# A perceiver block on eight cores: bias rows spread by TensorE, first attention's values in column halves, and the loads in another order

## The chip, the cores and the metric

One Trainium2 chip, eight cores, all running the same program on different batches. Each core has TensorE (PE, matmuls), VectorE (DVE), ScalarE (ACT), GpSimd (POOL) and SyncE (SP, which issues every DMA here). The batch is split over the cores: 16 batches of 64 queries, two per core, so one core holds 128 query tokens. Nothing is exchanged between cores. The metric is the device time of the slowest core, in microseconds (us).

## The reference, cut to what matters

```python
def xattn(q_in, kv, Wq, bq, Wk, bk, Wv, bv, Wo, bo):      # 16 heads of 32, 64 queries, 512 keys
    q, k, v = heads(q_in @ Wq + bq), heads(kv @ Wk + bk), heads(kv @ Wv + bv)
    attn = softmax(clip(q @ k.T / sqrt(32), -1e4, 1e4))
    attn = where(any(isnan(attn)), 1 / Nkv, attn)          # over ALL batches, not the core's own
    return (attn @ v) @ Wo + bo
def attn(x, w_qkv, w_out, b_out, gamma, beta):             # 32 heads of 32, 64 tokens
    q, k, v = heads(x @ w_qkv)
    out = softmax(q @ k.T / sqrt(32)) @ v @ w_out + b_out
    return (out - mean(out)) / sqrt(var(out) + eps) * gamma + beta
def ffn(x, W_fc, b_fc, A_fc, B_fc, W_proj, b_proj, A_proj, B_proj):
    # W is rounded to 8 bits by one scale per matrix: scale = max|W| / 127
    h = x @ quant(W_fc).T + b_fc + 2 * (x @ A_fc.T) @ B_fc.T
    return gelu(h) @ quant(W_proj).T + b_proj + 2 * (gelu(h) @ A_proj.T) @ B_proj.T
x = x + xattn(layernorm(x), ctx, ...)     # x: 16 x 64 x 512, ctx: 16 x 512 x 384
x = x + attn(layernorm(x), ...)
x = x + ffn(layernorm(x), ...)            # 512 -> 2048 -> 512
```

## The kernel before

Every engine's program is written out by hand, with semaphores; there is no scheduler. The order of the statements is the order on the engine. All loads are issued by SP from one queue, and the transfers run on the core's 16 DMA engines.

The stages, in order of time:

- **Keys, values and first attention.** `UNITS` is the list of 16 units: for batch 0 four key units and four value units, then the same for batch 1. A unit is nine 128x512 matmuls (three products of high and low parts for each of three chunks). The first six units come early; the others stand one by one beside the 16 steps `n` of the first attention (a step is a pair of heads). In step `n` PE runs `scores(n + 1)`, one unit, `turn_probs(n - 1)` (a transposition) and `weighted_values(n - 2)`; DVE takes the maximum and clamps; ACT takes the exponential, and copies of units.
- **The looks at the rest.** The reference replaces the attention everywhere if any value of any batch is NaN, so each core reads the other cores' inputs too. They are 14 tiles of 896 KB, `rest`, in a ring of `RING = 6` buffers, and each is read once by ACT (`see_rest`) or, in pairs, by DVE (`BY_VECTOR`). The tables `SEEN_BESIDE_BY_ACT` and `SEEN_BESIDE_BY_DVE` say beside which step. A load into a buffer waits until its last tile was seen (`seen`).
- **Second attention.** `piece(0)` to `piece(3)` make queries and keys from `wqkv`, `lscores` the scores, `values` the values, `lweighted` the weighted values, `project_latents` the projection by `wout` into `y2_banks`.
- **Scales of the ffn's weights.** DVE takes the largest magnitude of `wfc_raw` in four parts (`fc_part`) and of `wpj_raw` in four (`pj_part`). `whole_max(w)` joins them in one column per partition, `turn_maxima(w)` is a matmul on PE that spreads them, `scales(w)` finishes the scale. Then ACT and POOL round the weights (`fc_round`, `pj_round`, `fc_whole`).
- **Ffn.** `hidden`, Gelu, `project`, and the result is stored in two halves.

PE works with its operands' order fixed, so a wait in its program stops everything behind it. `keep_warm(n)` is `n` matmuls of ones without use, which fill waits.

The bias rows `bo`, `gamma`, `beta` and `b_proj` are loaded by DMAs that write the same 2 KB row to all 128 partitions (256 KB each). `b_out` is one row, multiplied by a row of ones.

Two places which the change moves, as the kernel before has them:

```python
        UNITS = [(kind, b, u) for b in range(B) for kind in ("keys", "values") for u in range(DC)]
        SEEN_BESIDE_BY_ACT = {1: (2,), 2: (3,), 3: (4,), 4: (5,), 6: (8,), 7: (9,), 8: (12,), 9: (13,)}
        SEEN_BESIDE_BY_DVE = {0: 0, 6: 6, 8: 10}
```

## Time and profile before

| what | value |
|---|---|
| time, median of 2 runs | 167.36 us (166.94 to 167.77) |
| time of the profiled execution | 166.65 us |
| its span, first to last instruction of the slowest core (core 0) | 164.9 us |
| spans of the eight cores | 159.3 to 164.9 us |
| PE busy | 152.0 us (92%) |
| DVE, ACT, POOL busy | 117.8, 97.1, 25.4 us |
| loaded from HBM per core | 37.33 MB, 228 GB/s over the span |

The profiled execution's own time lies 1.75 us above its span. A busy share is an average over stages with different limits: PE counts as busy in `keep_warm` too, and whether PE, a DMA or DVE sets the pace has to be read stage by stage.

### The profile page before, as it was taken

The page shows a single profiled execution, that of the slowest core. Times are in us where ns is not written, and L with a number is a line of the kernel's source. Part 1 is how long each engine was busy: PE and PEld are TensorE (multiplying, and loading weights), DVE is VectorE, ACT ScalarE, POOL GpSimd, SP SyncE. Part 2 cuts the span into 40 slices and gives each one's busy share as a digit, 9 for nine tenths or more (in the row PEclk, how much of TensorE's full clock was granted, in tenths as well). Part 3 has the DMA queues.
Part 4 walks back from the last instruction along what each step waited for, and adds up shares of the span by engine and source line. Part 5 has one row for each costly group of instructions (what it writes and reads, how often), then busy time and mean ns, then how long its engine had stood idle before and what let it go on. Part 6 is the DMA issues. An engine that isn't in the chain of part 4 may idle for free.

```text
span 164.9 us, 2800 instructions; the slowest of 8 cores (159.3 to 164.9 us)
## 1 busy us (share of the span) xinstructions
PE 152.0 (92%) x1074; PEld 126.8 (77%) x1074; DVE 117.8 (71%) x216; ACT 97.1 (59%) x173; POOL 25.4 (15%) x29
## 2 busy tenths in 40 slices
PE   7479999799999999599999999998999979899993
PEld 7357797588888888457798899995658769788992
DVE  0357679899888998364574637679948889999543
ACT  3264879669999771874551111114789987893500
POOL 8201000000000300000000070000744511740000
PEclk9956999999999999959999999999999999999999
DMA  4799999954999999999999999999999600000001
GB/s 91 177 316 321 301 339 340 329 209 157 287 264 314 330 348 290 317 308 352 342 330 205 246 294 302 324 312 206 213 331 385 204 8 0 0 4 0 0 0 64
DMA packets 9454, 37.76 MB, mean 229 GB/s; under 512 B 929, under 2 KB 2465, under 8 KB 7682
## 3 DMA queue, kind: packets, MB, share of 16 engines
q1 hardware_dynamic: 9442, 37.60, 74.2%
q8 instruction: 8, 0.13, 0.3%
q14 instruction: 4, 0.03, 0.1%
HBM read 37.33 MB, written 0.26 MB: 228 GB/s over the span
## 4 chain that ended last, share of the span: by engine, by line
PE 39%; DMA 27%; DVE 13%; ACT 11%; SPq 4%; issue 4%; POOL 0%; DVEq 0%
DMA wpj_raw<-wpj_dram 14%; DMA wq<-wq_dram 8%; PE banks L1199 5%; DMA rest<-rest_dram 5%; PE banks L1176 5%; ACT rest L415 4%; PE banks L1070 4%; PE banks L989 4%; PE banks L943 3%; DVE absmax L781 3%; ACT keys L423 3%; PE banks L928 2%; PE banks L956 2%; PE banks L1017 2%; PE banks L1003 2%
## 5 line engine op out<-in xcount | busy, mean ns | idle before, releaser
L989 PE MATMUL banks<-vals,probsT 128*128 128x66 f32 x128 | 17.0, 276 | 0.0
L943 PE MATMUL banks<-ones 128*128 128x128 f32 x106 | 15.5, 303 | 1.0 <-DVE ones L632 1.0
L989 PEld LDWEIGHTS banks<-vals,probsT 128*128 128x128 f32 x128 | 16.4, 201 | 0.0
L415 ACT ACTIVATE rest<-rest 128x1792 f32<-128x1792 f32 x8 | 13.6, 1703 | 3.9 <-DMA rest<-rest_dram 3.8
L943 PEld LDWEIGHTS banks<-ones 128*128 128x128 f32 x106 | 14.7, 215 | 1.4 <-DVE ones L632 1.0
L1070 PE MATMUL banks<-xnT,wqkv 128*128 128x128 f32 x128 | 14.7, 276 | 0.0
L663 DVE TENSOR_REDUCE rawmax<-banks 128x1 f32<-128x512 f32 x16 | 11.0, 690 | 4.9 <-PE banks L971 4.7
L1070 PEld LDWEIGHTS banks<-xnT,wqkv 128*128 128x128 f32 x128 | 14.4, 192 | 0.1
L928 PE MATMUL banks<-cth,wkh 128*128 128x512 f32 x24 | 11.0, 459 | 3.3 <-DVE ctl L612 3.3
L620 DVE SCALAR_TENSOR_TENSOR keys<-banks,col_biases,keys 64x512 fp32r<-64x512 f32 x16 | 12.0, 750 | 2.6 <-ACT keys L423 2.2
L781 DVE TENSOR_REDUCE absmax<-wfc_raw 128x1 f32<-128x2048 f32 x4 | 9.1, 2286 | 5.8 <-DMA wfc_raw<-wfc_dram 5.8
L423 ACT ACTIVATE keys<-banks,col_biases 64x512 fp32r<-64x512 f32 x16 | 10.9, 679 | 3.3 <-PE banks L928 3.1
L367 POOL TENSOR_TENSOR rstd<-variance,power 128x1 f32<-128x1 f32 x4 | 3.3, 818 | 54.4 <-DVE variance L598 54.4
L437 ACT ACTIVATE probs<-banks,negmax 128x512 f32<-128x512 f32 x16 | 10.9, 680 | 0.1
L970 PE MATMUL banks<-keys,q_high 128*128 128x512 f32 x16 | 7.7, 478 | 3.2 <-ACT probs L437 2.0
L928 PE MATMUL banks<-cth,wkl 128*128 128x512 f32 x24 | 10.6, 440 | 0.0
L781 DVE TENSOR_REDUCE absmax<-wpj_raw 128x1 f32<-128x2048 f32 x4 | 9.1, 2284 | 2.0 <-DMA wpj_raw<-wpj_dram 2.0
L928 PE MATMUL banks<-ctl,wkh 128*128 128x512 f32 x24 | 10.3, 431 | 0.0
L672 DVE TENSOR_SCALAR probs<-probs,bounds 128x512 f32<-128x512 f32 x16 | 8.2, 511 | 2.9 <-ACT probs L437 2.9
L978 PE MATMUL banks<-ident,probs 128*128 128x128 f32 x64 | 9.7, 275 | 0.0
L928 PE MATMUL banks<-wvh,ctl 128*128 128x512 f32 x24 | 9.4, 391 | 0.0
L928 PE MATMUL banks<-wvl,cth 128*128 128x512 f32 x24 | 9.4, 391 | 0.0
(175 smaller groups left out, 344.4 us busy)
## 6 DMA issues: line engine op xcount, KB each, us to landing
rest<-rest_dram SPq DMA_DIRECT2D x14, 896.0 KB, 15.3
wqkv<-wqkv_dram SPq DMA_DIRECT2D x6, 1024.0 KB, 14.6
wfc_raw<-wfc_dram SPq DMA_DIRECT2D x4, 1024.0 KB, 28.1
wpj_raw<-wpj_dram SPq DMA_DIRECT2D x4, 1024.0 KB, 20.4
wout<-wout_dram SPq DMA_DIRECT2D x1, 2048.0 KB, 35.0
wq<-wq_dram SPq DMA_DIRECT2D x1, 1024.0 KB, 12.5
wo<-wo_dram SPq DMA_DIRECT2D x1, 1024.0 KB, 15.5
ctx_raw<-ctx_dram SPq DMA_DIRECT2D x3, 256.0 KB, 6.0
```

The costliest lines, as they stand in the source:

```text
L415: act.activation(rest[(i + 2) % RING][:], rest[(i + 2) % RING][:], ACT.Copy, scale=0.0, accum_out=nansum[:, B * PAIRS + k - 1:B * PAIRS + ...
L423: act.activation(keys[b][own(e), 2 * u + e, :], unit_bank(w)[own(e), :], ACT.Identity, bias=bk[own(e), u:u + 1]).then_inc(k_high, 1)
L437: act.activation(probs[n % 2][:], S_ps[n % 2][:], ACT.Exp, bias=negmax[n % 2][:], accum_out=nansum[:, n:n + 1]).then_inc(exp_done, 1)
L620: dve.scalar_tensor_tensor(keys[b][own(1 - e), 2 * u + e, :], unit_bank(w)[own(e), :], bk[own(e), u:u + 1], keys[b][own(e), 2 * u + e, :]. ...
L663: dve.tensor_reduce(rawmax[n % 2][:], S_ps[n % 2][:], X, ALU.max, negate=True).then_inc(rawmax_ready, 1)
L781: dve.tensor_reduce(absmax[:, w, i:i + 1], raw, axes, ALU.max, apply_absolute_value=True).then_inc(part_seen, 1)
L928: mm = pe.matmul(unit_bank(w)[:], l, r, start=(k == 0), stop=(k == len(ops) - 1))
L943: pe.matmul(bank[:, 0:P], ones[:], ones[:], start=True, stop=True)
L978: mm = pe.transpose(T_ps[n % 2][:, c * P:(c + 1) * P], probs[n % 2][:, c * P:(c + 1) * P], ident[:])
L989: mm = pe.matmul(O_ps[g % 2][:, (j % 4) * 2 * VW:(j % 4 + 1) * 2 * VW], probsT[n % 2][:, c * P:(c + 1) * P], pair, start=(c == 0), stop=(c ...
L1070: mm = pe.matmul((S_ps + T_ps)[k][:, m * P:(m + 1) * P], wqkv[:, PIECES[k], c, m * P:(m + 1) * P], xnT[:, c, :], start=(c == 0), stop=(c = ...
L1176: pe.matmul((U + S_ps)[k][:], part[:, c, :], wfc[:, c, k * BANK:(k + 1) * BANK], start=(c == 0 and n == 0), stop=False)
```

## The change

- **Loads.** `wo` (1 MB) is no longer loaded in the middle of the `rest` tiles, but after the last piece of `wqkv`. `wout` (2 MB) is loaded before `wfc` and not after it, and `wpj` ahead of `b_fc`. The four broadcast rows (1 MB in all) are no longer loaded; the rows come as four single rows in `row_biases` (8 KB), and `b_proj` is folded into the rows of the low-rank part.
- **Rows.** TensorE spreads `gamma` and `beta` by a matmul with a row of ones into PSUM, ACT copies them to SBUF, and `bo` and `b_out` are added by a matmul that opens the accumulation. Some `keep_warm` matmuls go (12 to 4, 5 to 4, 2 to 1).
- **Column halves.** In `weighted_values` each head has a matmul of its own: 64 columns of weights, 33 moving columns, output in the lower or upper 64 partitions; eight matmuls a step instead of four.
- **Looks at the rest.** DVE takes four pairs (0, 2, 6, 10) and ACT six tiles; the steps beside which they stand are new. ACT makes all 16 copies of the transposed probabilities, of which DVE made the first ten.
- **Units.** For batch 1 key and value units alternate. The low part of batch 1's context is made by POOL in three pieces, not by DVE in one. The mean's product is made of two fast matmuls instead of one fp32 matmul.
- **Order in the second attention.** `turn_maxima(0)` stands before `lscores(0)` and `piece(3)`, and no longer after `piece(3)`. `turn_maxima(1)` stands in the first half of `project_latents`, not in the second. DVE runs `scales(0)` before `lmaximum(0)`, and one `pj_part` earlier.

On SP, in the stretch of the `rest` tiles, the ring's first reloads stand like this before the change (`seen_by_dve` and `seen_by_act` are the semaphores that count looks):

```order
L315 DMA rest_101<-rest_dram 128x1792 [waits seen_by_dve]
L315 DMA rest_102<-rest_dram 128x1792 [waits seen_by_dve]
L315 DMA rest_103<-rest_dram 128x1792 [waits seen_by_act]
L317 DMA wo<-wo_dram 128x2048
L318 DMA bo_rows<-bo_dram 128x512
L315 DMA rest_104<-rest_dram 128x1792 [waits seen_by_act]
L315 DMA rest_99<-rest_dram 128x1792 [waits seen_by_act]
```

and like this after it:

```order
L312 DMA rest_101<-rest_dram 128x1792 [waits seen_by_dve]
L312 DMA rest_102<-rest_dram 128x1792 [waits seen_by_dve]
L312 DMA rest_103<-rest_dram 128x1792 [waits seen_by_dve]
L312 DMA rest_104<-rest_dram 128x1792 [waits seen_by_dve]
L312 DMA rest_99<-rest_dram 128x1792 [waits seen_by_act]
L312 DMA rest_100<-rest_dram 128x1792 [waits seen_by_act]
```

The third and fourth reload now wait for DVE's second look, and `wo` and `bo_rows` are gone from between them. Further on in SP's queue, from the last pieces of `wqkv`, the order before is:

```order
L324 DMA wqkv<-wqkv_dram 128x2048 [waits seen_by_dve,seen_by_act] x3
L327 DMA bout_row<-b_out_dram 1x512 [waits q_ready]
L329 DMA gamma_rows<-gamma_dram 128x512
L329 DMA beta_rows<-beta_dram 128x512
L329 DMA b_proj_rows<-b_proj_dram 128x512
L330 DMA aT_raw<-aT_dram 128x320
L334 DMA wfc_raw<-wfc_dram 128x2048 [waits unit_ready]
L334 DMA wfc_raw<-wfc_dram 128x2048 x3
L337 DMA wout<-wout_dram 128x4096 [waits scores_ready]
L339 DMA bfc_raw<-b_fc_dram 96x2048 [waits piece_ready]
L341 DMA wpj_raw<-wpj_dram 128x4x512 x4
```

and after:

```order
L317 DMA wqkv<-wqkv_dram 128x2048 [waits seen_by_dve,seen_by_act] x3
L319 DMA wo<-wo_dram 128x2048
L321 DMA wout<-wout_dram 128x4096 [waits scores_ready]
L323 DMA aT_raw<-aT_dram 128x320 [waits q_ready]
L327 DMA wfc_raw<-wfc_dram 128x2048 [waits unit_ready]
L327 DMA wfc_raw<-wfc_dram 128x2048 x3
L332 DMA wpj_raw<-wpj_dram 128x4x512 [waits uniform_turned,scores_ready]
L332 DMA wpj_raw<-wpj_dram 128x4x512 x3
L334 DMA bfc_raw<-b_fc_dram 96x2048 [waits piece_ready]
```

`wo` and `wout`, 3 MB together, now stand between `wqkv` and `wfc`. On PE, from the third piece of the second attention, the order before is (L1070 pieces, L1096 scores, L1102 the spreading of the maxima, L1078 values):

```order
L1070 MATMUL banks<-xnT,wqkv 128x128 [waits wqkv_loaded0]
L1070 MATMUL banks<-xnT,wqkv 128x128 x15
L1096 MATMUL banks<-qkT 64x64 [waits piece_copied]
L1096 MATMUL banks<-qkT 64x64 x31
L1070 MATMUL banks<-xnT,wqkv 128x128 [waits wqkv_loaded1]
L1070 MATMUL banks<-xnT,wqkv 128x128 x15
L1102 MATMUL banks<-spread_max,ones 128x128 [waits max_spread]
L1078 MATMUL banks<-wqkv,xnT 128x512 [waits piece_copied,wqkv_loaded2]
```

and after:

```order
L1064 MATMUL banks<-xnT,wqkv 128x128 [waits wqkv_loaded0]
L1064 MATMUL banks<-xnT,wqkv 128x128 x15
L1098 MATMUL banks<-spread_max,ones 128x128 [waits max_spread,piece_copied]
L1092 MATMUL banks<-qkT 64x64 [waits rows_copied,piece_copied]
L1092 MATMUL banks<-qkT 64x64 x31
L1064 MATMUL banks<-xnT,wqkv 128x128 [waits wqkv_loaded1]
L1064 MATMUL banks<-xnT,wqkv 128x128 x15
L1072 MATMUL banks<-wqkv,xnT 128x512 [waits piece_copied,wqkv_loaded2]
```

The matmul that waits for the maxima of all of `wfc` now has the scores, the fourth piece and all that follows behind it.

The diff, cut to its core:

```diff
-BY_VECTOR = (0, 6, 10)
+BY_VECTOR = (0, 2, 6, 10)
-        UNITS = [(kind, b, u) for b in range(B) for kind in ("keys", "values") for u in range(DC)]
+        UNITS = [(kind, 0, u) for kind in ("keys", "values") for u in range(DC)]
+        UNITS += [(kind, 1, u) for u in range(DC) for kind in ("keys", "values")]
-        SEEN_BESIDE_BY_DVE = {0: 0, 6: 6, 8: 10}
+        SEEN_BESIDE_BY_ACT = {2: 4, 4: 5, 6: 8, 7: 9, 9: 12, 10: 13}
+        SEEN_BESIDE_BY_DVE = {1: 0, 3: 2, 5: 6, 7: 10}
...
             sp.dma_start(ctx_raw[1][:], a["ctx"][:, 1]).then_inc(ctx1_loaded, DMA)
+            sp.dma_start(row_biases[0:P:LR, :], a["rows"]).then_inc(rows_loaded, DMA)
...
-                if i == 8:
-                    sp.dma_start(wo[:], a["wo"]).then_inc(wo_loaded, DMA)
-                    sp.dma_start(bo_rows[:], a["bo"].partition_broadcast(P)).then_inc(bo_loaded, DMA)
...
+            sp.dma_start(wo[:], a["wo"]).then_inc(wo_loaded, DMA)
+            sp.wait_ge(scores_ready, PAIRS)
+            sp.dma_start(wout[:], a["wout"]).then_inc(wout_loaded, DMA)
             sp.wait_ge(q_ready, 1)
-            for n, t in (("gamma", gamma_rows), ("beta", beta_rows), ("b_proj", bproj_rows)):
-                sp.dma_start(t[:], a[n].partition_broadcast(P)).then_inc(rows_loaded, DMA)
...
             for c in range(CC):
+                pool.wait_ge(ctx_high, CC + c + 1)
+                pool.tensor_tensor(ctl[1][:, c, :], ctx_raw[1][:, c, :], cth[1][:, c, :].bitcast(F32), ALU.subtract).then_inc(ctx1_low, 1)
...
                 for c in range(SC):
-                    mm = pe.matmul(O_ps[g % 2][:, (j % 4) * 2 * VW:(j % 4 + 1) * 2 * VW], probsT[n % 2][:, c * P:(c + 1) * P], pair,
-                                   start=(c == 0), stop=(c == SC - 1))
+                    for e in range(2):
+                        head = vals[b][:, c].rearrange("p (g e j) d -> p g j e d", g=2, e=2)[:, j // 4, j % 4, e]
+                        mm = pe.matmul(O_ps[g % 2][own(e), (j % 4) * VW:(j % 4 + 1) * VW], probsT[n % 2][:, c * P + e * Q:c * P + (e + 1) * Q], head,
+                                       start=(c == 0), stop=(c == SC - 1))
...
+            for half in range(2):
+                pe.matmul(y_banks[half][:, 0:D // 2], ones[LR:LR + 1, :], bo_row[:, half * D // 2:(half + 1) * D // 2], start=True, stop=False)
+
             pe.wait_ge(wo_loaded, DMA)
...
-            keep_warm(12)
+            for i, row in enumerate((gamma_row, beta_row)):
+                pe.matmul(U[i][:], ones[LR * (2 + i):LR * (2 + i) + 1, :], row, start=True, stop=True).then_inc(rows_spread, 1)
+            keep_warm(4)
...
-                        if half == 1 and g == G - 2:
+                        if half == 0 and g == G - 2:
                             turn_maxima(1)
...
             piece(2)
+            pe.wait_ge(piece_copied, 2)
+            turn_maxima(0)
             lscores(0)
             piece(3)
-            turn_maxima(0)
```

## Rows read from the trace of the kernel before

**Rows 1.** The page: granted PE clock and DMA share, tenths in 40 slices of 4.1 us

```profile
PEclk9956999999999999959999999999999999999999
DMA  4799999954999999999999999999999600000001
```

**Rows 2.** The chain that ended last: start, length, what

```profile
105.99 23.75 DMA wpj_raw<-wpj_dram
...
132.81 2.21 DVE absmax L781
```

**Rows 3.** SP's issues in order of time: start, length, what

```profile
36.79 0.80 SPq L315 DMA_DIRECT2D rest<-rest_dram  x2
71.81 0.40 SPq L324 DMA_DIRECT2D wqkv<-wqkv_dram  x1
83.25 2.82 SPq L337 DMA_DIRECT2D wout<-wout_dram  x1
```

**Rows 4.** The last two of these issues: size, us from issue to landing

```profile
wqkv<-wqkv_dram SPq DMA_DIRECT2D x1, 1024.0 KB, 17.4
wout<-wout_dram SPq DMA_DIRECT2D x1, 2048.0 KB, 35.0
```

**Rows 5.** DVE: first look at rest, then maxima of wfc, idle before in brackets

```profile
34.73 2.02 DVE L630 SCALAR_TENSOR_TENSOR rest<-rest,rest 128x1792 f32<-128x1792 f32 x1
...
99.75 2.29 DVE L781 TENSOR_REDUCE absmax<-wfc_raw 128x1 f32<-128x2048 f32 x1 [3.13 <-DMA wfc_raw<-wfc_dram]
...
109.33 2.29 DVE L781 TENSOR_REDUCE absmax<-wfc_raw 128x1 f32<-128x2048 f32 x1 [1.00 <-DMA wfc_raw<-wfc_dram]
...
111.85 0.29 DVE L801 TENSOR_SCALAR spread_max<-ident,wmax 128x128 f32<-128x128 f32 x1
```

**Rows 6.** Windows of core 0: the last three columns are PEclk, DMA share, GB/s

```profile
36.00:38.00 2.00, 2.00 (x12) 1.69 (x11) 1.97 (x5) 1.98 (x2) 0.00 (x0) 1.00 0.03 11
38.00:40.00 2.00, 2.00 (x17) 1.78 (x15) 1.86 (x5) 1.98 (x7) 0.00 (x0) 1.00 0.40 104
...
70.00:74.00 4.00, 4.00 (x16) 2.31 (x15) 2.62 (x7) 3.06 (x8) 0.00 (x0) 0.57 0.98 307
...
122.00:128.00 6.00, 6.00 (x60) 4.54 (x59) 4.77 (x6) 5.21 (x9) 3.22 (x3) 1.00 1.05 386
```

**Rows 7.** The same view of core 1

```profile
38.00:40.00 2.00, 2.00 (x17) 1.87 (x15) 1.80 (x5) 1.95 (x5) 0.00 (x0) 1.00 1.01 419
```

**Rows 8.** ACT's looks at rest: the page's group, with the mean ns of one

```profile
L415 ACT ACTIVATE rest<-rest 128x1792 f32<-128x1792 f32 x8 | 13.6, 1703 | 3.9 <-DMA rest<-rest_dram 3.8
```

**Rows 9.** PE in order of time, 40 to 137 us

```profile
40.05 0.48 PE L970 MATMUL banks<-keys,q_high 128*128 128x512 f32 x1
...
43.93 0.47 PE L970 MATMUL banks<-keys,q_high 128*128 128x512 f32 x1
...
69.34 0.47 PE L970 MATMUL banks<-keys,q_high 128*128 128x512 f32 x1 [2.03 <-ACT probs L437]
...
74.83 1.00 PE L989 MATMUL banks<-vals,probsT 128*128 128x66 f32 x8
...
89.36 1.10 PE L1017 MATMUL banks<-wo,at 128*128 128x256 f32 x4 [0.18 <-DVE at L703]
...
96.82 10.90 PE L1070 MATMUL banks<-xnT,wqkv 128*128 128x128 f32 x96
107.65 1.06 PE L1096 MATMUL banks<-qkT 32*64 32x64 f32 x64
...
115.13 1.24 PE L1096 MATMUL banks<-qkT 32*64 32x64 f32 x64 [0.70 <-DVE allmax L805]
...
122.58 1.15 PE L1121 MATMUL banks<-lprobsT,lvals 128*64 128x64 f32 x32
...
135.57 0.49 PE L1102 MATMUL banks<-spread_max,ones 128*128 128x128 f32 x2 [0.95 <-DVE spread_max L801]
135.90 1.03 PE L1141 MATMUL banks<-wout,louts 128*128 128x256 f32 x4
```

More of the change, by code:

```diff
@@ L95, in perceiver @@
         xnT = place("xnT", [P, DC, TOK])
-        bo_rows = place("bo_rows", [P, D])
+        row_biases = place("row_biases", [P, D])
+        bout_row, bo_row, gamma_row, beta_row = (row_biases[LR * i:LR * i + 1, :] for i in range(4))
         col_biases = place("col_biases", [P, 3, DC])
@@ L124, in perceiver @@
         rows_of = Arena(nc, mid_at, mid_at + 8 * 1024)
-        gamma_rows, beta_rows, bproj_rows = (rows_of.place(f"{n}_rows", [P, D]) for n in ("gamma", "beta", "b_proj"))
-        bout_row = rows_of.place("bout_row", [1, D])
+        gamma_rows, beta_rows = (rows_of.place(f"{n}_rows", [P, D]) for n in ("gamma", "beta"))
         ring = Arena(nc, mid_at + 16 * 1024, mid_to)
@@ L336, in _ @@
             sp.wait_ge(scores_ready, B * PAIRS)
-            sp.dma_start(wout[:], a["wout"]).then_inc(wout_loaded, DMA)
+            sp.wait_ge(uniform_turned, 1)
+            for i in range(4):
+                sp.dma_start(wpj_raw[:, 4 * i:4 * i + 4, 0:D], a["wpj"][:, 4 * i:4 * i + 4, :]).then_inc(wpj_loaded[i], DMA)
             sp.wait_ge(piece_ready, 2)
             sp.dma_start(bfc_raw[:], a["b_fc"]).then_inc(bfc_loaded, DMA)
-            for i in range(4):
-                sp.dma_start(wpj_raw[:, 4 * i:4 * i + 4, 0:D], a["wpj"][:, 4 * i:4 * i + 4, :]).then_inc(wpj_loaded[i], DMA)
             sp.wait_ge(piece_ready, 6)
@@ L369, in _ @@
             invert_deviation(0)
-            pool.wait_ge(bo_loaded, DMA)
-            pool.wait_ge(xn_ready, 2)
-            pool.tensor_tensor(resid[:], resid[:], bo_rows[:], ALU.add).then_inc(x_biased, 1)
+            for c in range(CC):
+                pool.wait_ge(ctx_high, CC + c + 1)
+                pool.tensor_tensor(ctl[1][:, c, :], ctx_raw[1][:, c, :], cth[1][:, c, :].bitcast(F32), ALU.subtract).then_inc(ctx1_low, 1)
             invert_deviation(1)
@@ L549, in _, with high_rows @@
             copy_lturned(3)
-            fc_round(2, (1,))
+            act.wait_ge(bfc_loaded, DMA)
+            def high_rows(half):
+                act.copy(b_fc[:, half * F // 2:(half + 1) * F // 2], bfc_raw[:, half * F // 2:(half + 1) * F // 2]).then_inc(bfc_high, 1)
+            high_rows(0)
             take_louts(1)
-            fc_round(3)
-            act.wait_ge(bfc_loaded, DMA)
-            for half in range(2):
-                act.copy(b_fc[:, half * F // 2:(half + 1) * F // 2], bfc_raw[:, half * F // 2:(half + 1) * F // 2]).then_inc(bfc_high, 1)
+            high_rows(1)
             act.wait_ge(bpj_loaded, DMA)
@@ L828, in _ @@
             lmaximum(3)
+            pj_part(0)
             lsum(2)
             lsum(3)
-            for i in range(3):
+            for i in range(1, 4):
                 pj_part(i)
+            whole_max(1)
             dve.wait_ge(a_high, 2)
@@ L843, in _ @@
             moments_of_halves(2)
-            dve.wait_ge(rows_loaded, 4 * DMA)
+            dve.wait_ge(rows_copied, 1)
             for half in range(2):
@@ L1086, in lscores @@
                 pe.wait_ge(piece_copied, 2 * half + 2)
+                if not half:
+                    pe.wait_ge(rows_copied, 2)
                 if half:
@@ L1247 @@
     "x": (P, D), "ctx": (P, B, CC, S), "rest": (P, RESTS * REST), "wk": (P, CC, D), "wv": (P, CC, D), "wq": (P, DC, D), "wo": (P, DC, D),
-    "col_biases": (P, 3, DC), "bo": (D,), "b_out": (D,), "gamma": (D,), "beta": (D,), "b_proj": (D,),
+    "col_biases": (P, 3, DC), "rows": (4, D),
     "wqkv": (P, 6, DC, BANK), "wout": (P, G, D), "wfc": (P, DC, F), "wpj": (P, FT, D),
@@ L1294 @@
                                                      columns(by_pair_group(np.asarray(L0_xattn_bv)))], axis=1)),
-        "bo": np.asarray(L0_xattn_bo), "b_out": np.asarray(L0_attn_b_out), "gamma": np.asarray(L0_attn_ln_gamma),
-        "beta": np.asarray(L0_attn_ln_beta), "b_proj": np.asarray(L0_ffn_b_proj),
+        "rows": np.stack([np.asarray(v) for v in (L0_attn_b_out, L0_xattn_bo, L0_attn_ln_gamma, L0_attn_ln_beta)]),
         "wqkv": pieces(np.asarray(L0_attn_w_qkv)),
```

140 lines of the change are left out of this document (63 added, 77 removed).

## The prediction

> **What bounds the kernel now.** The page comes first: PE is busy for 92% of the span, but the DMA engines are busy in nearly every slice up to 131 us and idle after it, but for a hole of two slices near 35 us [rows 1]. So there are three candidates for the pace up to 131 us, and the chain that ended last decides among them for its last part: a transfer of wpj, then DVE's maximum of its last part, ending at 135.0 us [rows 2]. From there on the chain is compute (the second attention's normalisation, the ffn) for 164.9 - 135.0 = 29.9 us. PE is close behind: it waited only 0.95 us for the spread of wpj's maxima and had one group of four matmuls to do after it, until 136.9 [rows 9]. So two chains end together there, one of loads and maxima, and one of PE: the pieces from 96.8, scores, values, projection. A change that shortens only one of them gains next to nothing, and one that makes PE wait for a load loses the whole wait.
>
> PE's own order gives its fixed distances. From the start of the scores (107.65) to the end of the projection (136.9) are 29.3 us; of this 0.70 and 0.95 are waits [rows 9].
>
> **Part 1, the ring of rest tiles.** In the kernel before DVE's first look ends at 36.75 and SP reloads at once [rows 3, 5]. Data flows again at about 39.4: 11 GB/s until 38 us, 104 GB/s until 40 us [rows 6], so 2.6 us lie between issue and flow. After the change the first look stands one step later, but DVE no longer makes the context's low part before it; I take 0.8 us later (bounds 0 and a whole step of 43.93 - 40.05 = 3.9 us [rows 9]). The second look, for which the third and fourth reload now wait, stands two steps behind the first. ACT's look of step 2 (1.7 us [rows 8]) comes before the exponential that DVE needs, so I add 1.2 us: 37.6 + 7.8 + 1.2 = 46.6. In between the DMA engines have two tiles, 1.84 MB, at 307 GB/s [rows 6] 6.0 us: from 40.2 to 46.2. The next data flows at 46.6 + 2.6 = 49.2. That is a second hole of 3.0 us where wo was loaded before, and with the 0.8 a loss of 3.8 us. Every later load stands in the same queue, and so does PE's operand wo.
>
> **Part 2, when wo lands.** The last piece of wqkv landed at 71.81 + 17.4 = 89.2 [rows 3, 4]. Everything that was loaded before it (wo among it) but bo's 0.26 MB, 0.85 us at the same rate, is now loaded before wo lands. So wo lands at 89.2 - 0.85 + 3.8 = 92.2 if the hole is lost whole, at 88.4 if not at all. I take two thirds of it, 91.0, since a neighbour moved 419 GB/s while this core moved 104 [rows 6, 7], and 386 GB/s are seen here when others had ended [rows 6]: what one core leaves idle another can use, and a part returns.
>
> PE comes to wo long before. It loses the stall of 2.03 us at 69.3 [rows 9] (the tile for which ACT waited lands no later, since wo and bo are out of its way) and with it the low clock of 70 to 74 us (granted 0.57, the lower level of 1.2 GHz for most of it [rows 6]), 4.0 x 0.43 = 1.7 us. The column halves: a step's weighted values took up to 1.00 us, and sixteen matmuls of 64 weight and 64 moving columns in alternating halves 1.15 us [rows 9], so eight take 0.58 and a step gains between 0 and 0.4 us; this row is nearest. ACT's ten more copies and PE's waits for them take some of that back in the steps before. Six steps at 0.4 and the two terms bring PE to wo at 89.36 - 2.0 - 1.7 - 2.4 = 83.3. All of this, and the mixed units, only makes PE wait longer: 91.0 - 83.3 = 7.7 us. Its cover is the load. The start of project_attention moves from 89.36 to 91.0, +1.6, and after such a stall the clock is low again; priced like the one at 70 us, up to 1.7, of which DVE's statistics hide a part: I take 1.0. The pieces start at 96.8 + 2.6 = 99.4 and the third ends 10.9 later, at 110.3.
>
> The spreading of gamma and beta costs PE two fp32 matmuls of 512 columns, against eight keep_warm matmuls less, all while PE waits for DVE's statistics: nothing. Without that cover they would cost about twice 0.9 us (a group of four of the 256-column matmuls on wo took 1.10 [rows 9]).
>
> **Part 3, when the maxima of wfc are ready.** Behind wo come wout (2.1 MB), aT and wfc. At 307 GB/s wout takes 6.8 us; by its landing at 83.25 + 35.0 = 118.2, behind wfc's at 109.3 [rows 3 to 5], it takes 8.9, but part of that is b_fc's traffic in the same stretch. I take 6.8. aT takes 0.5. wfc's four parts landed 3.2 us apart ((109.33 - 99.75) / 3 [rows 5]), so 12.8. Sum: 91.0 + 6.8 + 0.5 + 12.8 = 111.1, against 109.3 before: the 1 MB of rows saved is less than the 2 MB moved ahead. From the last landing to PE's matmul on the maxima are 2.29 + 0.2 + 0.3 and gaps, 111.85 + 0.29 - 109.33 = 2.8, with the semaphore 3.0 [rows 5]: 114.1.
>
> Before, this matmul stood behind the fourth piece, and nobody waited for it. Now scores, fourth piece, values, all of it is queued behind it on PE, and behind these ACT's exponentials and DVE's sums. PE is there at 110.3 and waits 3.8 us. From here to the end of the projection: 29.3 less the two waits of 0.70 and 0.95, which fall (wpj's maxima now come early), plus 0.2 for the matmul itself, less some 0.5 for one keep_warm and a bias matmul less: 27.4. So the projection ends at 114.1 + 27.4 = 141.5, against 136.9: +4.6. The stall of 2.03 us was followed by the low clock, and this one is longer; I add 1.2 of the 1.7 us. Sum: +5.8.
>
> **Part 4, wpj.** It lands behind wfc: four parts at 3.2 us, 111.1 + 12.8 = 123.9, where the last was looked at from 132.8 before. DVE has then its own work: it is through with wpj's maxima at about 114.1 + 20 (four maxima of 2.29, and before them eight reductions of the attention), 134 to 136, ahead of the projection at 141.5. So the wait at the end of the chain before goes, and what is late next is PE. b_fc, now behind wpj, lands some 4 us later than wpj, near 128, and ACT needs it near 135; if it came later, louts and with it PE would slip one for one. The rest of the ffn is the same chain of 27.6 us. The add of b_proj on POOL stood beside it and is worth nothing.
>
> **The sum.** 166.65 of the profiled execution + 5.8 = 172.5. That execution lies 0.7 under the median of the runs, inside their spread. Bounds: with no hole and wfc at the pace of wqkv, wo lands at 88.4 and wfc at 108.3, and the sum is +1.8; with the whole hole, wout at 8.9 and the whole price of the clock, wfc lands at 114.4 and the sum is +4.6 + 3.3 + 1.7 = +9.6.
>
> **Rivals.** (a) The hole is given back: the neighbours' pause and the core's own fall apart, and transfers run faster afterwards. For it speaks the 419 GB/s of core 1; against it, that all cores run the same program and their pauses overlap. The Trainium skill, page HBM Reference, section Specifications (TRN2), says that two cores share a domain's bandwidth and that one alone moves clearly more than its share; the 419 against 307 agree with it. With wfc at 108.3 it gives 168.5 to 170: no difference of 2%, which is about what a measurement of this kernel can tell from no change. (b) The loads are not the bound I take them for, and the change is faster: the last six rest tiles (5.5 MB) end at 49.2 + 17.9 = 67.1, and with a rate like the 386 GB/s of 122 to 128 us from there on [rows 6] the 13.8 MB up to wfc's end take 35.8 us: wfc lands at 102.9, and wo at 86.1. The maxima at 105.9 then meet PE's arrival there, the projection ends at 133.3, and the time is 166.65 - 3.6 = 163.0. It decides from where wfc lands before 106.5 (106.5 + 3.0 + 27.4 = 136.9); then the early wpj pays too. Against it: with all cores at work the rate was 307 and less. (c) The column halves do not do what they say: the switching between halves costs what the narrower product saves. It changes nothing of the end while PE waits for wo. The Trainium skill, page TensorEngine Tiling (Array Packing), section Key Properties, says that changing the tiling mode drains the engine. No wait of that kind stands out beside the 1.15 us of the 64-column matmuls, and by that rule the arrival at wo would be some steps' tenths later, under the same cover.
>
> **Chances.** Slower by over 2% (my sum and its upper side) 0.58; within 2%, mostly (a), 0.27; faster by over 2%, (b), 0.15. The likeliest is the sum, 172.5. The range takes in (a) and the upper bound with the median's 0.7, 166.65 + 9.6 + 0.7 = 177, and on the lower side it goes to 165.5, leaving out (b) and what lies beyond the upper bound.
>
> **What would show it.** In the profile after: a second dip of the DMA tenths near 46 to 49 us; PE idle for 5 to 9 us before the matmuls on wo, with wo's transfer as its releaser; PE idle for 2 to 6 us before the spread of wfc's maxima, followed by a low PEclk in one slice; no wait of PE or DVE for wpj; the second attention's projection ending after 139. If wo lands before 87 or wfc's last part is looked at before 107, my step on the loads is wrong; if PE's idle time stands elsewhere (at copies of probabilities), the step on ACT is.

## The result and the profile after

| kernel | median of the runs | ratio to the kernel before, 95% interval |
|---|---|---|
| before | 167.61 us (166.94 to 169.28) | 1 |
| changed | 174.25 us (173.8 to 180.45) | 1.0377 (1.0342 to 1.0412) |

The change made the kernel slower by 3.8%. The profiled execution took 174.44 us, its slowest core (now core 1) 172.7 us from first to last instruction, against 164.9. The prediction (172.5, range 165.5 to 177.0, slower with 0.58) had the sign, and a sum 1.75 us too small. (Ratios are of fast executions alone; the profiles of `wfc_first`, `looks_earlier`, `all_four` and `all_five` have two stretches of up to 16 us each, before 40 us and again behind 102 us, in which all cores stood at a granted clock of 0.81, and that of `before_pool_low` is of a slower execution, so no end is read from these five.)

The page of the changed kernel, in 40 slices of 4.3 us, answers to [rows 1]:

```profile
PEclk9969999659999999999997599999999999999998
DMA  6799999910745999999999999999992000000001
GB/s 83 211 338 321 324 342 318 324 55 0 258 175 166 272 304 317 354 344 317 342 330 332 366 320 347 342 323 340 324 185 70 4 0 0 0 4 0 0 0 61
```

There is a long pause of the loads where there was a short one (slices 9 and 10, 55 and 0 GB/s), a second one behind it (12 and 13), and PE's clock, besides the fall near 10 us that both kernels have, falls near 34 us, which the prediction did not have, and near 95 us, in the stall before wo. The windows of core 1 give the pauses in us. (The columns are the stretch, its length, the busy time of PE, weight load, DVE, ACT and POOL, then PEclk, DMA share and GB/s, as in [rows 6].)

```profile
32.00:36.00 4.00, 3.27 (x8) 2.61 (x9) 2.76 (x6) 0.96 (x3) 1.80 (x2) 0.50 0.72 238
36.00:40.00 4.00, 4.00 (x14) 3.18 (x13) 1.29 (x4) 1.45 (x4) 0.00 (x0) 0.67 0.02 9
40.00:44.00 4.00, 4.00 (x23) 3.23 (x21) 3.15 (x5) 1.93 (x5) 0.00 (x0) 1.00 0.01 2
...
48.00:52.00 4.00, 3.49 (x31) 2.87 (x29) 3.90 (x9) 2.67 (x8) 0.00 (x0) 1.00 0.34 135
52.00:56.00 4.00, 4.00 (x38) 3.13 (x35) 2.46 (x6) 3.69 (x6) 0.00 (x0) 1.00 0.53 170
```

Unused share times length: 1.1 + 3.9 + 4.0 = 9.0 us in the first pause, 2.6 + 1.9 = 4.5 us in the second. DVE's two first looks stand at the end of these pauses, and SP's reload 0.03 us behind the end of the first ([rows 3, 5] before: 34.73 and 36.79):

```profile
39.87 2.02 DVE L626 SCALAR_TENSOR_TENSOR rest<-rest,rest 128x1792 f32<-128x1792 f32 x1
49.51 2.02 DVE L626 SCALAR_TENSOR_TENSOR rest<-rest,rest 128x1792 f32<-128x1792 f32 x1
```

```profile
41.92 18.59 SPq L312 DMA_DIRECT2D rest<-rest_dram  x8
...
78.98 0.51 SPq L319 DMA_DIRECT2D wo<-wo_dram  x1
```

**Why the first look is late.** The timeline of DVE, GpSimd and PE from 29 us on, of the kernel before and then of the changed one (start, length, what, idle time before it):

```profile
29.51 0.69 DVE L656 TENSOR_TENSOR q_low<-qT,q_high 32x512 fp32r<-32x512 f32 x1
30.23 0.42 DVE L657 CAST q_high<-q_high 32x512 fp32r<-32x512 f32 x1
...
30.71 0.50 PE L970 MATMUL banks<-keys,q_high 128*128 128x512 f32 x1 [1.06 <-DVE q_high L657]
```

```profile
29.18 4.62 POOL L366 TENSOR_TENSOR ctl<-ctx_raw,cth 128x512 fp32r<-128x512 f32 x3 [14.61 <-ACT cth L463]
...
29.62 1.65 DVE L652 TENSOR_TENSOR q_low<-qT,q_high 32x512 fp32r<-32x512 f32 x1
31.30 1.37 DVE L653 CAST q_high<-q_high 32x512 fp32r<-32x512 f32 x1
32.70 0.69 DVE L659 TENSOR_REDUCE rawmax<-banks 128x1 f32<-128x512 f32 x1
...
32.73 0.80 PE L956 MATMUL banks<-keys,q_high 128*128 128x512 f32 x1 [3.00 <-DVE q_high L653]
```

GpSimd's subtractions of the context's low part run beside the last two of DVE's instructions on the queries, and these take 0.96 and 0.95 us longer than the same ones before. The Trainium skill, page SBUF — State Buffer, section Who interferes with whom, says that a DVE instruction with two inputs in SBUF contends with a GpSimd instruction that reads SBUF, and so does a cast in a two-port mode, where the one that comes second is blocked until the first ends. The two lengths agree with it, and so does DVE's maximum right behind them, which has one input and keeps its 0.69 us beside the same GpSimd work; no row shows a port. The trace writes the wait into the instruction's own length, not into DVE's idle time. All eight cores show the 1.65 us, and a wait of PE of 3.0 us behind it.

In core 1 the clock then is at the lower level (granted 0.50 from 32 to 36 us), and the unit of nine matmuls behind the wait runs at half speed. Seven cores show this fall; core 5 waits as long without it, and its first look starts at 37.0 us, where the others' start between 37.9 and 39.9. In the slowest core the first look is 39.87 - 34.73 = 5.1 us later, and the ring stands still for as long; its place one step later is in this figure too, and the experiments take the two apart.

PE from wo to the end of the projection, to be laid beside [rows 9] (the trace writes each fp32 matmul of the program as two records, so x16 is eight statements):

```profile
89.59 1.12 PE L1040 MATMUL banks<-row_biases,ones 1*128 1x256 f32 x4
95.62 2.08 PE L1005 MATMUL banks<-wo,at 128*128 128x256 f32 x4 [4.91 <-DMA wo<-wo_dram]
...
97.71 3.91 PE L1005 MATMUL banks<-wo,at 128*128 128x256 f32 x12
...
105.16 10.91 PE L1064 MATMUL banks<-xnT,wqkv 128*128 128x128 f32 x96
117.57 0.46 PE L1098 MATMUL banks<-spread_max,ones 128*128 128x128 f32 x2 [1.51 <-DVE spread_max L788]
...
141.54 0.38 PE L1098 MATMUL banks<-spread_max,ones 128*128 128x128 f32 x2
141.76 3.19 PE L1135 MATMUL banks<-wout,louts 128*128 128x256 f32 x14
```

and DVE's last part of wfc in the same stretch:

```profile
114.62 2.29 DVE L768 TENSOR_REDUCE absmax<-wfc_raw 128x1 f32<-128x2048 f32 x1 [0.93 <-DMA wfc_raw<-wfc_dram]
...
117.14 0.29 DVE L788 TENSOR_SCALAR spread_max<-ident,wmax 128x128 f32<-128x128 f32 x1
```

PE waits twice: 4.91 us for wo, 1.51 us for the maxima of wfc. For wpj's maxima it does not wait (141.54). The projection ends at 141.76 + 3.19 = 144.95, against 136.93, and the rest takes 27.7 us.

### The profile page after: what moved, and what is told of

Read it like the earlier page. It is cut to its first block, busy times and chain, and to the rows that moved or that the text cites. A ratio compares the mean times of both kernels' runs of the same rounds, so it can differ in the third digit from the quotient of the medians.

```text
span 172.7 us, 3023 instructions; the slowest of 8 cores (168.3 to 172.7 us)
## 1 busy us (share of the span) xinstructions
PE 150.7 (87%) x1190; PEld 121.6 (70%) x1190; DVE 111.6 (65%) x206; ACT 98.3 (57%) x178; POOL 26.5 (15%) x30
## 4 chain that ended last, share of the span: by engine, by line
PE 41%; DMA 33%; DVE 11%; issue 5%; SPq 4%; ACT 4%; POOL 0%; DVEq 0%; ACTq 0%
DMA wfc_raw<-wfc_dram 19%; DMA wq<-wq_dram 7%; DMA rest<-rest_dram 7%; PE banks L914 6%; PE banks L1194 5%; PE banks L1171 4%; PE banks L1072 4%; PE banks L1135 4%; PE banks L942 2%; PE banks L1064 2%; DVE q_low L652 2%; DVE keys L616 2%; ACT keys L415 2%; DVE q_high L653 2%; PE banks L956 2%
## 5 line engine op out<-in xcount | busy, mean ns | idle before, releaser
L468 ACT COPY probsT<-banks 128x512 f32<-128x512 f32 x16 | 9.4, 585 | 9.3 <-PE banks L964 9.3
L929 PE MATMUL banks<-ones 128*128 128x128 f32 x82 | 12.6, 308 | 1.0 <-DVE ones L628 1.0
L929 PEld LDWEIGHTS banks<-ones 128*128 128x128 f32 x82 | 11.7, 219 | 2.4 <-issue 1.1
L976 PEld LDWEIGHTS banks<-vals,probsT 128*64 128x64 f32 x256 | 8.8, 137 | 2.5 <-issue 2.5
L976 PE MATMUL banks<-vals,probsT 128*64 128x33 f32 x256 | 10.5, 226 | 0.0
L407 ACT ACTIVATE rest<-rest 128x1792 f32<-128x1792 f32 x6 | 10.3, 1710 | 0.1
L1005 PE MATMUL banks<-wo,at 128*128 128x256 f32 x16 | 6.0, 539 | 4.9 <-DMA wo<-wo_dram 4.9
L914 PE MATMUL banks<-wvh,cth 128*128 128x512 f32 x24 | 10.2, 424 | 0.0
L914 PE MATMUL banks<-wvl,cth 128*128 128x512 f32 x24 | 10.1, 421 | 0.0
L914 PE MATMUL banks<-wvh,ctl 128*128 128x512 f32 x24 | 10.1, 420 | 0.0
```

The costliest lines, as they stand in the source:

```text
L407: act.activation(rest[(i + 2) % RING][:], rest[(i + 2) % RING][:], ACT.Copy, scale=0.0, accum_out=nansum[:, B * PAIRS + k - 1:B * PAIRS + ...
L468: act.copy(probsT[n % 2][:], T_ps[n % 2][:]).then_inc(probs_copied, 1)
L914: mm = pe.matmul(unit_bank(w)[:], l, r, start=(k == 0), stop=(k == len(ops) - 1))
L929: pe.matmul(bank[:, 0:P], ones[:], ones[:], start=True, stop=True)
L976: mm = pe.matmul(O_ps[g % 2][own(e), (j % 4) * VW:(j % 4 + 1) * VW], probsT[n % 2][:, c * P + e * Q:c * P + (e + 1) * Q], head, start=(c = ...
```

## Experiments

The places that matter, as medians of the eight cores in each profile (us): start of DVE's first and second look, PE's start on wo and its wait for it, its matmul on the maxima of wfc and its wait, and the end of the projection. A dash stands where a stretch at a clock of 0.81 lies in the figure.

| kernel | ratio (interval) | look 1 | look 2 | wo (wait) | maxima (wait) | projection ends |
|---|---|---|---|---|---|---|
| before | 1 | 34.2 | 55.8 | 86.2 (0) | 109.9 (0) | 134.6 |
| changed | 1.038 (1.034 to 1.041) | 38.3 | 47.6 | 94.1 (5.0) | 116.0 (0.7) | 143.6 |
| ctl_by_vector | 1.021 (1.011 to 1.030) | 35.4 | 44.3 | 91.3 (5.6) | 113.7 (1.2) | 141.2 |
| wo_early | 1.054 (1.044 to 1.065) | 38.5 | 48.0 | 93.0 (0) | 117.2 (5.4) | 146.5 |
| wo_early_wfc_first | 1.011 (1.007 to 1.016) | 38.5 | 47.9 | 92.1 (0) | 111.1 (0) | 138.4 |
| ring_before | 1.041 (1.035 to 1.048) | 34.2 | 59.7 | 94.0 (4.9) | 115.9 (1.1) | 143.3 |
| all_five | 1.000 (0.994 to 1.006) | 34.2 | 43.6 | 87.6 (0) | - (0) | - |
| loads_and_looks_before | 0.970 (0.963 to 0.977) | 33.9 | 56.3 | 86.6 (0) | 105.0 (0) | 132.3 |
| before_halves | 0.999 (0.994 to 1.003) | 34.6 | 56.0 | 86.7 (0) | 110.9 (0.5) | 134.0 |
| kept_without_halves | 0.972 (0.965 to 0.979) | 34.3 | 57.2 | 87.7 (0) | 106.3 (0) | 133.6 |

**GpSimd's part (`ctl_by_vector`, and `before_pool_low` from the other side).**

```diff
-            for c in range(CC):
-                pool.wait_ge(ctx_high, CC + c + 1)
-                pool.tensor_tensor(ctl[1][:, c, :], ctx_raw[1][:, c, :], cth[1][:, c, :].bitcast(F32), ALU.subtract).then_inc(ctx1_low, 1)
...
+                if n == 0:
+                    dve.wait_ge(ctx_high, 2 * CC)
+                    low(ctl[1][:], ctx_raw[1][:], cth[1][:], ctx1_low)
```

> The changed kernel, with the low part of batch 1's context made by DVE again, in one instruction in step 0. Theory A (GpSimd's three subtractions slow DVE's work on the high and low queries beside them, 0.68 to 1.65 us and 0.42 to 1.37 us, and PE waits 3.0 us and falls to the low clock): these two instructions return to 0.68 and 0.42, PE's wait before the second scores returns to 1.1 us, DVE's first look starts near 37.5 to 38.6 and not at 39.9, and wo lands 1.5 to 2.5 us earlier: 171.5 to 172.7 us, a ratio near 1.026. Theory B (the delay of the look is only its place one step later, and the load order does the rest): DVE's instruction of 1.6 us comes on top, 174 us or more, a ratio of 1.038 to 1.045.

172.55 us, ratio 1.0206 (1.011 to 1.030). DVE and PE of its slowest core:

```profile
29.93 0.69 DVE L648 TENSOR_TENSOR q_low<-qT,q_high 32x512 fp32r<-32x512 f32 x1
30.64 0.42 DVE L649 CAST q_high<-q_high 32x512 fp32r<-32x512 f32 x1
...
31.12 0.50 PE L954 MATMUL banks<-keys,q_high 128*128 128x512 f32 x1 [1.11 <-DVE q_high L649]
```

The two instructions and the wait are back at the lengths before, although DVE now also makes the low part (1.75 us); the first look comes 2.9 us earlier in the median, wo 2.8 us. Theory A holds: 1.0377 - 1.0206 = 1.7% of the 3.8% is GpSimd's part (0.7 to 2.7% by the two intervals; the two ratios are from different chips, each against the kernel before on its own).

`before_pool_low` is the kernel before with this diff the other way round.

> The kernel before, with only this part of the change: GpSimd makes the low part of batch 1's context in three pieces, and DVE no longer makes it in step 0. Theory A (contention of GpSimd with DVE): the two DVE instructions beside it take about 1.6 and 1.4 us, PE waits about 3 us before the second scores with a low clock behind it, and DVE's first look comes 1 to 3 us later although 1.6 us of DVE's work are gone: 168 to 170 us, ratio 1.004 to 1.016. Theory B (no contention that matters): the first look comes 1.6 us earlier and the time is 165.5 to 167 us, ratio 0.99 to 1.0.

Ratio 1.010 (0.9995 to 1.021), from two executions only. GpSimd and DVE show the same lengths in this kernel of otherwise old code:

```profile
28.30 4.64 POOL L373 TENSOR_TENSOR ctl<-ctx_raw,cth 128x512 fp32r<-128x512 f32 x3 [14.06 <-ACT cth L475]
...
28.74 1.65 DVE L660 TENSOR_TENSOR q_low<-qT,q_high 32x512 fp32r<-32x512 f32 x1
30.42 1.37 DVE L661 CAST q_high<-q_high 32x512 fp32r<-32x512 f32 x1
```

So the contention is shown twice. Its price here is open between nothing and 2.1%. Theory A missed in one point: the first look (34.6 in the median, against 34.2) came hardly later, and not by 1 to 3 us. That the 1.6 us which DVE saved in step 0, just ahead of it, made up for the rest is argued, not shown.

**The order of the loads (`wo_early`, `wo_early_wfc_first`, `wfc_first`).**

```diff
+                if i == 8:
+                    sp.dma_start(wo[:], a["wo"]).then_inc(wo_loaded, DMA)
...
-            sp.dma_start(wo[:], a["wo"]).then_inc(wo_loaded, DMA)
-            sp.wait_ge(scores_ready, PAIRS)
-            sp.dma_start(wout[:], a["wout"]).then_inc(wout_loaded, DMA)
...
             sp.wait_ge(scores_ready, B * PAIRS)
+            sp.dma_start(wout[:], a["wout"]).then_inc(wout_loaded, DMA)
```

The first piece with the first removed line is `wo_early`, the other lines are `wfc_first`, all of it is `wo_early_wfc_first`.

> The changed kernel, with wo loaded after the ninth rest tile as before the change. Theory A (two gates in series: wo, then the maxima of wfc, whose landing does not move when 1 MB ahead of it changes its place): PE's wait of 4.9 us for wo goes, but its wait for the maxima grows from 1.5 to about 6 us; 173.5 to 174.5 us, ratio 1.035 to 1.04. Theory B (the wait for wo is a loss of its own, with its low clock): 168.5 to 169.5 us, ratio 1.007 to 1.012.

178.25 us, ratio 1.0544 (1.044 to 1.065): slower than the changed kernel, which neither theory had. The gates behaved as theory A says: no wait for wo, and 6.21 us for the maxima in the slowest core. What both lacked is what comes behind a wait of that length:

```profile
118.69 0.77 PE L1099 MATMUL banks<-spread_max,ones 128*128 128x128 f32 x2 [6.21 <-DVE spread_max L789]
119.39 1.65 PE L1093 MATMUL banks<-qkT 32*64 32x64 f32 x64
120.96 6.12 PE L1065 MATMUL banks<-xnT,wqkv 128*128 128x128 f32 x32
```

```profile
112.00:118.00 6.00, 0.48 (x5) 0.29 (x3) 4.23 (x2) 0.59 (x1) 0.00 (x0) 0.79 1.01 329
118.00:122.00 4.00, 3.31 (x71) 3.00 (x72) 2.62 (x10) 1.55 (x1) 0.00 (x0) 0.50 1.00 341
122.00:126.00 4.00, 4.00 (x21) 4.00 (x21) 2.08 (x5) 2.87 (x3) 1.04 (x1) 0.53 1.04 311
```

The clock is at its lower level for some 8 us, from 116 us on, and the fourth piece takes 6.12 us, where in the kernel before it took 3.84:

```profile
108.65 3.84 PE L1070 MATMUL banks<-xnT,wqkv 128*128 128x128 f32 x32
```

And from this matmul to the projection's end it is 149.24 - 118.69 = 30.6 us, not the 27.4 of the changed kernel. There is a second loss: with wo ahead of the last tiles of rest, DVE's fourth look waits 6.7 us for its tile and PE 3.8 us at 73.8 us.

> The changed kernel, with wout loaded behind wfc as before the change; wo stays behind wqkv. Theory A (gates in series: wo at 95.6 holds PE, and the maxima of wfc only 1.5 us more): wfc is ready 6.3 us earlier, but PE cannot be there earlier than wo lets it, so only the 1.5 us are gained: 172.5 to 173.5 us, ratio 1.028 to 1.034. Theory B (the 2 MB of wout ahead of wfc are the loss): up to 6.3 us are gained, 168 to 169 us, ratio 1.003 to 1.01.

174.76 us, ratio 1.0376 (1.023 to 1.052): theory B is out. The maxima of wfc were ready 4.4 us earlier in the median (111.2 and not 115.6), and in no core did PE wait for them; wo had held it, with a wait of 4.5 us in the median. Whether the 1.5 us of the wait are gained, as theory A had it (1.028 to 1.034), is inside the interval (1.023 to 1.052), but not shown.

> The changed kernel, with wo after the ninth rest tile and wout behind wfc, both as before the change. Theory A (the gates are wo and the maxima of wfc): wfc lands 6.3 us earlier, near 108.3, its maxima are ready near 111.3, PE comes there near 109.6 and waits 1.7 us; the end moves by 117.6 - 111.3 = 6.3 us: 168 to 169.5 us, ratio 1.003 to 1.012. Theory B (the order of the loads only moves the wait on, to wpj, whose last part lands at 129.9 as before): the maxima of wpj become the gate and 170.5 to 172 us are left, ratio near 1.02.

170.25 us, ratio 1.0111 (1.007 to 1.016), at the upper end of theory A's range (1.003 to 1.012), with no wait for wo or for the maxima in any core. The two edits gain 2.7% together, where the one gains nothing that shows and the other loses 1.7%. They are gates in series, as the prediction had them.

**The looks (`looks_earlier`, `ring_before`).**

```diff
-        SEEN_BESIDE_BY_DVE = {1: 0, 3: 2, 5: 6, 7: 10}
+        SEEN_BESIDE_BY_DVE = {0: 0, 2: 2, 5: 6, 7: 10}
```

> The changed kernel, with DVE's first two looks at rest beside steps 0 and 2 and not 1 and 3. Theory A (loads in one queue are the pace, and the ring's pause is never given back): the first look starts near 35 to 37, every later landing moves 2 to 3 us ahead, and the time falls to 170.5 to 172.5 us, ratio 1.015 to 1.027. Theory B (the pause is given back by a faster rate afterwards, or PE sets the pace): 173.5 to 174.5 us, ratio 1.035 to 1.04.

174.88 us, ratio 1.0394 (1.031 to 1.048): no gain, and theory A fell. The first look starts at 34.5 in the median, 3.8 us earlier, but the second at 46.4, only 1.2 us earlier, and wo is there 0.5 us earlier. The look follows PE's steps, and these still run behind GpSimd's part; with that part undone too, in `all_four`, the second look starts at 43.5. What the first look gives, the ring loses while it waits for the second.

`ring_before` undoes the whole of the looks:

```diff
-BY_VECTOR = (0, 2, 6, 10)
+BY_VECTOR = (0, 6, 10)
+BY_SCALAR = 10
-        SEEN_BESIDE_BY_ACT = {2: 4, 4: 5, 6: 8, 7: 9, 9: 12, 10: 13}
-        SEEN_BESIDE_BY_DVE = {1: 0, 3: 2, 5: 6, 7: 10}
+        SEEN_BESIDE_BY_ACT = {1: (2,), 2: (3,), 3: (4,), 4: (5,), 6: (8,), 7: (9,), 8: (12,), 9: (13,)}
+        SEEN_BESIDE_BY_DVE = {0: 0, 6: 6, 8: 10}
...
+                if 0 < n <= BY_SCALAR:
+                    copy_turned(n - 1)
```

> The changed kernel, with only the looks at rest shared out as before the change: three pairs by DVE, eight tiles by ScalarE, beside the old steps, and the first ten copies of the transposed probabilities by DVE. Everything else, GpSimd's part too, stays changed. Theory A (the second pause of the ring costs its 3 to 4 us to every later load): one pause only, wo lands near 90 to 92 and not 95.6, the maxima of wfc are ready 3 to 4 us earlier: 170 to 171.5 us, ratio 1.013 to 1.022. Theory B (the pause is mostly given back, or the extra work of ScalarE and DVE in the steps takes the place of it): ratio 1.03 to 1.04.

175.5 us, ratio 1.0414 (1.035 to 1.048). Theory A, my own on the ring, fell again, and of theory B's reasons the first is not it. The pause is not given back, it has moved (the DMA tenths of its slowest core, and that core from 56 to 64 us):

```profile
DMA  5799999939987407999999999999991000000001
```

```profile
56.00:60.00 4.00, 4.00 (x34) 3.25 (x33) 2.21 (x5) 1.99 (x5) 0.00 (x0) 1.00 0.52 201
60.00:64.00 4.00, 4.00 (x34) 3.24 (x33) 3.87 (x7) 3.99 (x7) 0.00 (x0) 1.00 0.00 0
```

With the old looks the tiles of ScalarE come back early, but the next ones wait for DVE's look of step 6. In the kernel before, wo and bo's rows (1.3 MB) stood between the tiles of the ring: the last tile issued ahead of that look landed at 61.2 us in the median, and the next load was issued at 57.8, before the queue was empty. In `ring_before` the same tile lands at 57.7 and the next load is issued at 61.8, so the queue is empty for 4 us. The place of wo and the sharing of the looks belong together, and neither gained anything alone (1.054 and 1.041).

**Parts together (`all_four`, `all_five`, `loads_and_looks_before`).** These join the edits above: `all_four` those of `ctl_by_vector`, `looks_earlier` and `wo_early_wfc_first`; `loads_and_looks_before` takes `ring_before` in place of `looks_earlier`. `all_five` adds this to the first, and puts DVE's and ScalarE's order around the scale back as well:

```diff
-            pe.wait_ge(piece_copied, 2)
-            turn_maxima(0)
             lscores(0)
             piece(3)
+            turn_maxima(0)
```

> The changed kernel with four of its parts undone: the context's low part by DVE, looks beside steps 0 and 2, wo after the ninth rest tile, wout behind wfc. Kept are the rows spread by TensorE, the column halves, the mixed units and the maxima ahead of the scores. Theory A (the parts undone hold the whole loss, and about 1.7% for GpSimd's part and 1% for the looks come on top of the 1.011 of the load order alone): ratio 0.98 to 0.995, 164 to 167 us. Theory B (PE's own work is the bound once the loads are right, and the rest of the change costs what it saves): ratio 1.0 to 1.01.

166.97 us, ratio 0.9995 (0.994 to 1.005): between the ranges of theory A (0.98 to 0.995) and theory B (1.0 to 1.01), and its interval reaches into both. The loss is gone, but nothing is gained. The second pause is still there (wo stands behind the third reload, which waits for the second look), so the fourth look waits up to 4.3 us for its tile.

> As the one before, and the matmul on the maxima of wfc behind the fourth piece again, with DVE's and ScalarE's order as before the change. Theory A (PE still waits 1 to 2 us for the maxima in the place ahead of the scores): another 1 us is gained, ratio 0.975 to 0.99. Theory B (no wait is left there, and the later scale delays the second half of the scores and the rounding of wfc instead): the same as the one before, or up to 1 us slower.

168.44 us, ratio 1.0001 (0.994 to 1.006): theory B, as far as intervals of 0.6% each way can tell. With the maxima ready in time their place in PE's order is worth nothing that shows.

> As the one before, with three more parts undone: the low part by DVE, wo after the ninth rest tile, wout behind wfc. Of the change it keeps the rows spread by TensorE (1 MB less to load), the column halves, the mixed units, the mean's product and the maxima ahead of the scores. Theory A (these parts are worth something once nothing waits: 1 MB is 3.3 us of loading, the halves 0.25 us in each of 16 steps): ratio 0.975 to 0.99, 163 to 165.5 us. Theory B (the end is set by other work, and they are worth nothing): ratio 0.995 to 1.005.

163.58 us, ratio 0.9698 (0.963 to 0.977), the fastest of all, and faster than either kernel. Theory B is out, and it is 0.5% below theory A's range (0.975 to 0.99). The page (slices of 4.0 us) has one short pause and no second, and the loads end earlier than in [rows 1]:

```profile
PEclk9999999999999999957999999999999999999999
DMA  4799999984999988999999999999996000000001
```

It differs from `all_four` in the looks (with the ten copies by DVE) alone, and that is 3% here, where it was nothing in `ring_before`. There wo did not stand ahead of the gap; here the last tile ahead of it lands at 60.1 us, and the next load is issued at 58.4.

**Column halves (`before_halves`, `kept_without_halves`).** The first adds the change's piece in `weighted_values`, and DVE's reading of the new places, to the kernel before:

```diff
-                pair = ...[:, j // 4, j % 4]
-                mm = pe.matmul(O_ps[g % 2][:, (j % 4) * 2 * VW:(j % 4 + 1) * 2 * VW], probsT[n % 2][:, c * P:(c + 1) * P], pair, ...)
+                for e in range(2):
+                    head = ...[:, j // 4, j % 4, e]
+                    mm = pe.matmul(O_ps[g % 2][own(e), (j % 4) * VW:(j % 4 + 1) * VW], probsT[n % 2][:, c * P + e * Q:c * P + (e + 1) * Q], head, ...)
```

> The kernel before, with only the column halves in the first attention's weighted values. Theory A (a step of PE gets 0.25 us shorter, but in the kernel before a step is paced by ScalarE in its first half, and later by PE): PE comes to wo 1 to 3 us earlier, the maxima of wfc and wpj come when the loads let them, and the end moves by 0 to 1.5 us: ratio 0.99 to 1.0. Theory B (the tiling costs a drain in each switch): steps get no shorter, ratio 1.0 to 1.005.

167.76 us, ratio 0.9987 (0.994 to 1.003): by time not to be told from no change, and in the ranges of both theories.

`kept_without_halves` is `loads_and_looks_before` with the same piece undone.

> The kernel of 163.58 us (ratio 0.970), with the column halves undone as well: four matmuls of 66 columns per step again. Of the change it keeps the bias rows spread by TensorE (1 MB less to load), the mixed units, the mean's product in two fast matmuls and the maxima ahead of the scores. Theory A (PE is the chain there from 69 us on, without a wait, so the eight steps behind its last stall each lose 0.22 to 0.25 us, while the steps before it have the stall of 3 us as cover): 1.8 to 2.0 us slower, ratio 0.979 to 0.983. Theory B (the loads are still the pace, and the whole gain is the 1 MB): ratio 0.968 to 0.974. Theory C (all 16 steps count): 4 us slower, ratio 0.992 or more.

163.87 us, ratio 0.9721 (0.965 to 0.979): in theory B's range (0.968 to 0.974). Theory A's lower bound (0.979) is just the end of the interval, and theory C (0.992 or more) is out. Against the 0.9698 with the halves no difference shows. The trace says more. One step without the halves (four transpositions, the weighted values, what comes next), and then one with them:

```profile
81.02 0.60 PE L976 MATMUL banks<-ident,probs 128*128 128x128 f32 x4
81.46 1.00 PE L987 MATMUL banks<-vals,probsT 128*128 128x66 f32 x8
82.30 0.44 PE L941 MATMUL banks<-ones 128*128 128x128 f32 x2
```

```profile
81.54 0.60 PE L974 MATMUL banks<-ident,probs 128*128 128x128 f32 x4
82.07 0.66 PE L986 MATMUL banks<-vals,probsT 128*64 128x33 f32 x16
82.66 0.49 PE L939 MATMUL banks<-ones 128*128 128x128 f32 x2
```

The weighted values give way to the next matmul after 0.84 us without the halves and after 0.59 with them. But the switch costs something: the weighted values start 0.44 us behind the first transposition without the halves, and 0.53 us with them. All eight cores of the five profiles read for this (the kernel before, the changed one, `before_halves` and these two) show the same 0.09 us where the clock is at its upper level. So a step gains some 0.15 us, 2.4 us in sixteen steps. In the medians 1.1 us of this are there at wo (87.7 without, 86.6 with) and 1.3 us at the projection's end (133.6, 132.3), though the two profiles are of different chips. Part of the rest lies under PE's wait near 69 us for work behind a tile of rest: in the median 1.5 us without and 2.2 us with the halves, and 0.6 us in the kernel before against 1.8 us in `before_halves`.

## Why the prediction came out as it did, step by step

- **The bound** (loads up to 131 us, PE close behind) was right for the kernels that wait for loads. The gates stand in series, as it had them: `wfc_first` brings wfc's maxima 4.4 us earlier and no change of the time shows, and with wo early as well 2.7% are gained. In `all_four`, `all_five` and `loads_and_looks_before` PE waits for neither gate; what is left there are its own steps, with their waits for tiles of rest.
- **Part 1, the ring. The step that failed.** "I take 0.8 us later" was 5.1 us in the slowest core and 4.1 in the median. The bounds of it, 0 to 3.9 us, were those of the place in the steps; that GpSimd's new work runs beside DVE's chain on the queries, and what PE's clock does behind a wait of 3 us there, was in no term of the sum. `ctl_by_vector` puts 2.9 us of the 4.1 on it. The second pause was 4.5 us, not 3.0, with the second look ending at 51.5, not 46.6.
- **Part 2, wo.** Predicted landing 91.0 (88.4 to 92.2), measured 95.6, outside its bounds. Against the 88.4 without a pause that is 7.2 us, of 5.1 + 4.5 = 9.6 us lost in the ring: an estimate, from the slowest cores of two profiles, that three quarters of the pauses stay lost. The prediction took two thirds of its 3.8 us, so the rule was near and the pauses were mis-sized. PE's arrival was predicted at 83.3 and is 95.62 - 4.91 = 90.7: the same late steps, a smaller gain from the halves (0.15 us a step, not 0.4), and two waits for probabilities, 0.96 us at 74.3 and 0.72 us at 78.9. So the wait is 4.9 and not 7.7 us: two errors in one difference, of which only the landing counts. The price of the clock (1.0) was too small: the sixteen matmuls on wo alone took 2.08 + 3.91 us and not 1.10 + 2.88, and the pieces start 9.5 us behind wo's landing, not 8.4.
- **Part 3, the maxima.** wout took 6.3 us (6.8 predicted), wfc's parts 3.1 us each (3.2), landing to matmul 117.57 - 114.62 = 2.95 us (3.0), matmul to the projection's end 27.4 us (27.4). From wo's landing to wfc's it was 19.0 us (20.1), so the maxima came 3.5 us late and not 4.6. PE's wait for them was 1.5 us and not 3.8, since PE itself came late. Here no low clock followed, so the 1.2 us that I added for it fell away; in `wo_early` the clock was low behind the wait of 6.2 us, and the stretch was 3.2 us longer.
- **Part 4, wpj.** No wait for it, as predicted. The tail took 27.7 us; the prediction's 27.6 is 27.9 in the trace before, and its sum does not use it.
- **The sum** was +5.8 us for a span that grew by 7.8. In its own terms: +3.5 for the late maxima, -1.2 for the clock behind them, and -0.2 in the tail. That the total came so near is in part luck: wo landed 4.6 us too late, and 1.1 us of faster loads and the 1.2 us of clock that fell away took half of that back.
- **Signs.** Of those it named, the second pause, the wait for wo's transfer, no wait for wpj and the projection's end after 139 us came. The wait for wo (4.9 us) is just under its 5 to 9, the wait for wfc's maxima (1.5 us) under its 2 to 6, and no fall of the clock follows it in this core.
- **Rivals.** (a), the pause given back, did not happen but for about a quarter. (b) did not: wfc's last look came at 114.6, far from 106.5. (c) is half right: the switch to column halves shows, as 0.09 us a step, but the narrower product saves more than that, and the time does not show either.

That the causes do not add up was not foreseen either: undone alone, GpSimd's part gives 1.7%, the order of the loads 2.7%, the looks nothing; undone together, 1.038 - 0.970 = 6.8%. These ratios are from several chips, with intervals of 0.4 to 1.0% each way; the gap between 4.4 and 6.8% is larger.
